# A decoder layer on one core: the value products of attention and mLSTM with probabilities as stationary weights

### Which function is being tuned?

```python
scores = jnp.einsum('bshd,bthd->bhst', q, k) * scale
attn = jax.nn.softmax(scores, axis=-1)
out = jnp.einsum('bhst,bthd->bshd', attn, v)          # attention
out = out.reshape(b, s, HIDDEN) @ Wo
...
C = qk * D                                            # mLSTM, D is zero above the diagonal
normalizer = jnp.maximum(jnp.abs(C.sum(-1, keepdims=True)), jnp.exp(-max_log_D))
h = jnp.einsum('bhst,bhtd->bhsd', C / (normalizer + EPS), vh)
```

### What was edited?

The probabilities become the weights (128x128) and the values the moving side, 33 columns wide: 32 values and a column of ones, whose result is the sum. An attention pair is still eight float32 products, but of 128x128 weights with 33 columns in place of 128x32 weights with 256 columns. An mLSTM head is three products (the block above the diagonal is left out) in place of four of 256 or 128 columns. Rows come out, so the mLSTM transposes of numerators and sums go (`turn_num`, `turn_den`), and ScalarE reads the rows straight from PSUM. Attention is divided in rows by VectorE, in two halves, and is then transposed by eight TensorE transposes and copied by ScalarE. The gate weights shrink from 128 to 64 columns, and `qk_sb` moves into the space of `hid` and `sq`. Cut to its core:

```diff
-                def av2(i):
-                    wait(pe, weighted_done, y, 2 * i + 2)
...
-                    for t, cols, part in ((0, slice(0, S), slice(0, S)), (1, slice(P, S), slice(S, 384))):
-                        for j in range(2):
...
-                            nc.tensor.matmul(ps[lo:lo + HD, 4 + i // 4, col + cols.start:col + cols.stop], ctx_sb[:, t, h, :],
-                                             weighted[:, h % 4, part], start=t == 0, stop=t == 1)
...
-                            ins = nc.tensor.matmul(ps[lo:lo + HD, 6, cols], one_col[:, i // 2, :], weighted[:, h % 4, part],
-                                                   start=t == 0 and i < 2, stop=t == 1 and i >= PAIRS - 2)
+                def av2(h):
+                    wait(pe, weighted_done, y, h + 1)
...
+                    hs, rows = rows_of(h // HB)
+                    for t, q, lo in ((0, 0, 0), (0, 1, P), (1, 1, S)):
+                        ins = nc.tensor.matmul(rows[:, q, h - hs.start, :], weighted[:, h % 4, lo:lo + P], ctx_sb[:, t, h, :],
+                                               start=t == 0, stop=t == q)
+                    ins.then_inc(av2_done.sem, 1)
...
-                        if h % 2 and h >= 3:
-                            av2(h // 2 - 1)
-                        if h == FIRST_NUM + 1:
-                            turn_num(0)
-                    av2(PAIRS - 1)
+                        if h >= 2:
+                            av2(h - 2)
+                    av2(H - 2)
+                    av2(H - 1)
...
-                    c, cols = i // 2, slice(S * (i // 4), S * (i // 4) + S)
-                    for t in range(ST):
-                        for weights, bank, lo in ((v_sb[:, t, c, :], 4 + c % 2, P // 2 * (i % 2)),
-                                                  (ones_k[:, :], 6 + c % 2, P // 2 * (1 - i % 2))):
-                            for j in range(2):
-                                ins = nc.tensor.matmul(ps[lo + HD * j:lo + HD * j + HD, bank, cols], weights,
-                                                       probs[:, i % 2, j, t, :], start=t == 0, stop=t == ST - 1)
+                    for j in range(2):
+                        h = 2 * i + j
+                        cols = slice(HX * (h % HALF), HX * (h % HALF) + HX)
+                        for q in range(ST):
+                            for t in range(ST):
+                                ins = nc.tensor.matmul(ps[:, 4 + 2 * half + q, cols], probs[:, i % 2, j, t, P * q:P * q + P],
+                                                       v_sb[:, t, h // GQ, :], start=t == 0, stop=t == ST - 1)
                     ins.then_inc(av_pair.sem, 1)
+
+                def turn_att(half):
+                    wait(pe, att_done, b, half + 1)
+                    wait(pe, p_done, b, PAIRS - 1)
+                    for c in (2 * half, 2 * half + 1):
+                        for t in range(ST):
+                            ins = nc.tensor.transpose(ps[:, half, S * (c % 2) + P * t:S * (c % 2) + P * t + P],
+                                                      att_rows[:, t, P * c:P * c + P], id_sb[:, :])
+                    ins.then_inc(attT_ready.sem, 1)
...
-                def average(c):
...
-                    nc.vector.reciprocal(arden[:, :], ps[:, 6 + c % 2, cols]).then_inc(arden_done.sem, 1)
...
+                def average(half):
...
+                    nc.vector.reciprocal(arden[:, half, :, :], rows[:, :, :, HD]).then_inc(arden_done.sem, 1)
...
+                    nc.vector.tensor_tensor(att_rows[:, :, cols].rearrange("p t (h d) -> p t h d", d=HD), rows[:, :, :, 0:HD],
+                                            bcast(arden[:, half, :, :], [P, ST, HALF, HD]), ALU.mult).then_inc(att_done.sem, 1)
```

More of the change, by code:

```diff
@@ L28 @@
 HALF = H // 2
+HX = HD + 1
+HB = 7
 GR = 2 * H
@@ L112, in decoder_layer @@
                         pairs_in=[sem(f"pairs_in{q}") for q in range(W)], base_out=Signal(sem("base_out"), 16), base_last=sem("base_last"), ready=sem("tables_ready"),
-                        free_at=Signal(sem("av2_pair"), PAIRS), down_read=Signal(sem("base_done"), ST),
+                        free_at=Signal(sem("av2_done"), H), down_read=Signal(sem("base_done"), ST),
                         all_added=[sem(f"ey_added{s}") for s in range(2)])
@@ L137, in attention_and_mlstm @@
         wo_sb = sb("wo_sb", [P, KC, D])
-        gw_hi = sb("gw_hi", [P, 2 * KC, P], F32R)
-        gw_lo = sb("gw_lo", [P, 2 * KC, P], F32R)
+        gw_hi = sb("gw_hi", [P, 2 * KC, 2 * GR], F32R)
+        gw_lo = sb("gw_lo", [P, 2 * KC, 2 * GR], F32R)
         q_stack = sb("q_stack", [98, H, S], F32R)
@@ L164, in attention_and_mlstm @@
         x_sb = sb("x_sb", [P, ST, D])
-        qk_sb = sb("qk_sb", [P, ST, QKH, HD])
-        v_sb = sb("v_sb", [P, ST, KV, HD])
+        v_sb = sb("v_sb", [P, ST, KV, HX])
         qkT_hi = sb("qkT_hi", [P, KC + 1, S], F32R)
@@ L172, in attention_and_mlstm @@
         probs = sb("probs", [P, 2, 2, ST, S])
-        arden = sb("arden", [P, S])
-        mask_sb = arden[:, 0:P]
+        arden = sb("arden", [P, 2, ST, HALF])
+        att_rows = sb("att_rows", [P, ST, D])
+        mask_sb = sb("mask_sb", [P, P])
         ones_k = sb("ones_k", [P, HD])
@@ L185, in attention_and_mlstm @@
         ctxT_lo = sb("ctxT_lo", [P, KC, S], F32R)
-        ctx_sb = sb("ctx_sb", [P, ST, H, HD])
+        ctx_raw = sb("ctx_raw", [P, ST, H, HD])
+        ctx_sb = sb("ctx_sb", [P, ST, H, HX])
         cmean = sb("cmean", [P, ST * H])
@@ L197, in attention_and_mlstm @@
         lo_sign = sb("lo_sign", [GR, 1])
-        one_col = sb("one_col", [P, GQ, HD])
         g_col = sb("g_col", [P, ST, H])
@@ L202, in attention_and_mlstm @@
         weighted = sb("weighted", [P, 4, 384])
-        denT = sb("denT", [P, S])
         mrden = sb("mrden", [P, ST, H])
-        hid = sb("hid", [P, ST, H, HD])
-        sq = sb("sq", [P, ST, H, HD])
+        hid_sq = sb("hid_sq", [P, 2, ST * H * HD])
+        hid, sq = (hid_sq[:, q, :].rearrange("p (t h d) -> p t h d", h=H, d=HD) for q in range(2))
+        qk_sb = hid_sq[:, :, :].rearrange("p a n -> p (a n)")[:, 2 * QKH * ROT:2 * QKH * ROT + ST * QKH * HD]\
+            .rearrange("p (t h d) -> p t h d", h=QKH, d=HD)
         hid_flat = hid[:, :, :, :].rearrange("p t h d -> p (t h d)")
@@ L243, in attention_and_mlstm @@
         hT = sb("hT", [P, SC, S])
-        numT = x2T[:, :, :].rearrange("p (a c) s -> p a (c s)", a=2)
         weighted_flat = weighted[:, :, :].rearrange("p a s -> p (a s)")
@@ L247, in attention_and_mlstm @@
         gw_raw = weighted_flat[:, 0:6 * KC * H].rearrange("p (k g h) -> p k g h", g=2, h=H)
-        gw_f = hT[:, :, :].rearrange("p c (a n) -> p (c a) n", n=P)
+        gw_f = hT[:, 0:2, :].rearrange("p c (a n) -> p (c a) n", n=2 * GR)
         ps = ctx.enter_context(nc.psum_tensor("ps", [P, 8, 512], F32))
@@ L273, in attention_and_mlstm @@
         av_pair = sig("av_pair", PAIRS)
-        arden_done, att_done = sig("arden_done", KC), sig("att_done", KC)
+        arden_done, att_done, attT_ready, attT_done = sig("arden_done", 2), sig("att_done", 2), sig("attT_ready", 2), sig("attT_done", 2)
         wo_ready, h_done = sig("wo_ready", ST), sig("h_done", ST)
@@ L288, in attention_and_mlstm @@
         decay_done, weighted_done = sig("decay_done", H), sig("weighted_done", H)
[L289 to L292, removed]
+        av2_done = tables.free_at
+        hid_done, tail_step = sig("hid_done", 3), sig("tail_step", 7)
         hsq_done = sig("hsq_done", 1)
@@ L319, in attention_and_mlstm @@
         FIRST_S, MAXIMA_AT = 6, 6 + H // 2
-        FIRST_NUM, FIRST_HID = 10, 13
+        FIRST_HID = 10
         RANKS_AT, PLACES_AT, SHARES_AT = 1, 3, 9
@@ L324, in scored_beside, with rows_of @@
             return range(2 * (h - FIRST_S), 2 * (h - FIRST_S) + 2) if FIRST_S <= h < MAXIMA_AT else ()
+        def rows_of(g):
+            hs = slice(HB * g, min(HB * g + HB, H))
+            n = hs.stop - hs.start
+            return hs, ps[:, 4 + g, 0:ST * n * HX].rearrange("p (t h d) -> p t h d", t=ST, d=HX)
         def qk2_bank(h):
@@ L402, in _ @@
             nc.gpsimd.memset(gb_sb[:, :], 0.0).then_inc(consts.sem, 1)
-            nc.gpsimd.memset(one_col[:, :, :], 0.0).then_inc(fills.sem, 1)
+            nc.gpsimd.memset(ctx_sb[:, :, :, HD:HX], 1.0).then_inc(fills.sem, 1)
             nc.gpsimd.memset(gw_f[:, :, :], 0.0).then_inc(fills.sem, 1)
@@ L412, in _ @@
                 nc.gpsimd.iota(no_pairs[:, j, :, 0], [[1, P]], base=N + P * j, channel_multiplier=0).then_inc(fills.sem, 1)
-            for r in range(GQ):
-                nc.gpsimd.memset(one_col[:, r, r:r + 1], 1.0).then_inc(pro.sem, 1)
+            nc.gpsimd.memset(v_sb[:, :, :, HD:HX], 1.0).then_inc(pro.sem, 1)
             pool.dma_start(x_sb[:, :, :], x_v[0]).then_inc(x_in.sem, 16)
@@ L425, in _ @@
                            no_rows.unsqueeze(1).to_broadcast([P, SPARE // P, D])).then_inc(ids_clear.sem, 16)
-            pool.wait_ge(pro.sem, 2 + GQ)
```

(146 more changed lines are left out.)

### Where does the old version spend its time?

The page is one execution under the profiler, slowest core; times in us unless marked ns, Lnnn a source line. Parts: engine busy times, 40 slices in busy tenths (PEclk is TensorE's granted clock), DMA queues, the critical chain, the costliest instruction groups (busy, mean ns, idle before and its releaser), DMA issues. The chain is left out here.

```text
span 2117.2 us, 35701 instructions
## 1 busy us (share of the span) xinstructions
PE 1875.4 (89%) x11010; PEld 1185.0 (56%) x11011; DVE 1197.4 (57%) x2474; ACT 650.4 (31%) x1358; POOL 693.2 (33%) x754
## 2 busy tenths in 40 slices
PE   3879999998989999898989989898969999999990
PEld 1456575756656575665757566574744444444440
DVE  2567766766776676677667667777442222222225
ACT  1142433324243342424333242433402222221224
POOL 3124133332413333241333324133133444444430
PEclk8789999999999999999999999999889999999995
DMA  7153242334424233442423443232233666666549
GB/s 270 44 124 104 47 117 71 87 91 95 112 58 117 66 91 91 102 112 50 117 71 87 102 96 107 51 98 61 62 135 73 150 150 169 150 122 143 90 76 330
DMA packets 151847, 226.95 MB, mean 107 GB/s; under 512 B 32448, under 2 KB 107200, under 8 KB 149056
## 3 DMA queue, kind: packets, MB, share of 16 engines
q1 hardware_dynamic: 101616, 132.94, 24.3%
q0 software_dynamic: 38336, 92.38, 18.4%
q10 hardware_dynamic: 11792, 0.61, 0.4%
HBM read 94.70 MB, written 48.83 MB: 68 GB/s over the span
## 5 line engine op out<-in xcount | busy, mean ns | idle before, releaser
L1554 PE MATMUL ps<-ug_w,rowsT 128*128 x640 | 293.3, 602 | 7.7 <-SPq L1403 4.6
L1554 PEld LDWEIGHTS ps<-ug_w,rowsT 128*128 128x128 f32 x640 | 123.1, 193 | 163.6 <-issue 163.6
L1443 POOL DMA_INDIRECT sum_rows<-y_sb,pairs x80 | 127.3, 1591 | 250.4 <-DVE y_sb L1521 129.4
L948 DVE SCALAR_TENSOR_TENSOR weighted<-ps,decay 128x384 f32<-128x384 f32 x256 | 140.2, 553 | 84.8 <-PE ps L1169 67.5
L976 DVE RECIPROCAL arden<-ps 128x256 f32<-128x256 f32 x64 | 112.5, 1758 | 132.0 <-PE ps L1300 128.4
L1043 PE MATMUL ps<-wqkv_sb,xT_sb 128*128 128x256 f32 (+1 forms) x512 | 172.4, 490 | 15.9 <-ACT maskr_sb L524 15.9
L1509 DVE SCALAR_TENSOR_TENSOR silu<-tanh,ps 128x256 f32<-128x256 f32 x80 | 33.7, 422 | 252.1 <-ACT tanh L1464 243.2
L931 DVE TENSOR_REDUCE smax<-ps 128x2 f32<-128x512 f32 x256 | 163.9, 681 | 18.1 <-PE ps L1226 18.0
L476 POOL DMA_INDIRECT routed_ids<-pair_w,pos_w x64 | 64.0, 1000 | 326.2 <-DVE pair_w L747 290.5
L641 ACT ACTIVATE probs<-ps 128x1024 f32<-128x1024 f32 x128 | 130.4, 1024 | 108.3 <-PE ps L1277 108.3
L620 ACT ACTIVATE decay<-ps,g_col 128x256 f32<-128x256 f32 x256 | 121.4, 474 | 136.8 <-PE ps L1152 87.7
(11 more groups left out here) (253 smaller groups left out, 3845.3 us busy)
## 6 DMA issues: line engine op xcount, KB each, us to landing
q_stack<-qkT_hi SPq DMA_DIRECT2D x128, 128.0 KB, 3.7
mk_stack<-ctxT_hi SPq DMA_DIRECT2D x128, 128.0 KB, 4.7
mq_stack<-qkT_hi SPq DMA_DIRECT2D x128, 128.0 KB, 2.4
ug_w<-in_expert_ug SPq DMA_DIRECT2D x16, 1024.0 KB, 6.1
xT_sb<-in_xT SPq DMA_DIRECT2D x16, 512.0 KB, 3.3
x_sb<-in_x POOLq DMA_DIRECT2D x16, 512.0 KB, 4.0
ctxT_sb<-in_ctxT POOLq DMA_DIRECT2D x16, 512.0 KB, 3.7
q_stack<-qkT_lo SPq DMA_DIRECT2D x64, 128.0 KB, 4.4
```

What stands on the lines that cost most here:

```text
L948: nc.vector.scalar_tensor_tensor(weighted[:, h % 4, :], ps[:, qk2_bank(h), 0:384], SCALE, decay[:, h % 2, :], ALU.mult, ALU.mult).then_inc ...
L1443: pool.indirect_dma_start(out=sum_dram, out_offset=bass.IndirectOffsetOnAxis(ap=tables.pairs[:, m, 0:1], axis=0), in_=y_sb[:, m % W, :], i ...
L1554: ins = nc.tensor.matmul(ps[:, 2 + k % 2, :], rowsT[:, k % 2, c, :], ug_w[:, bass.ds(slot, 1), c, :].rearrange("p o n -> p (o n)"), start= ...
```

### How fast was the old version?

| | before |
|---|---|
| median of 3 runs | 2119.73 us (2117.14 to 2122.27) |
| profiled execution, its time / its span | 2118.84 us / 2117.2 us |
| granted TensorE clock, mean (1 is full) | 0.954 |
| TensorE matmul (PE) | 1875.4 us, 89% |
| TensorE weight load (PEld, overlaps PE) | 1185.0 us, 56% |
| VectorE (DVE) | 1197.4 us, 57% |
| ScalarE (ACT) | 650.4 us, 31% |
| GpSimd (POOL) | 693.2 us, 33% |

### What did the forecast say?

It took TensorE to bound the bodies: 7.0 (attention) plus 5.0 (mLSTM) less 2.6 (waits filled) plus 0.4 (new wait), given as 9 to 9.5 us per sequence, 145 over sixteen, taken as 138: 2258 us, between 2195 and 2295.

### What happened to the run time?

Run time went up by 22.8%.

The kernel after takes 2599.16 us against 2117.72 us, both medians of eight runs: 481 us slower. One of the eight runs of the kernel before took 6390.11 us; over the fast runs alone the kernel after takes 1.228 times as long (95% interval 1.226 to 1.230).

The account below looks back on a forecast made before the run.

Parts of the forecast that it names:

- 16 instructions from 1024.35 to 1026.23, 0.118 us each: Spacing of the router's product (128x128 float32 weights, 16 columns), taken as the price of each new value product in both stages.
- the direction: Whole kernel: slower, with a chance of 0.90, against 0.07 for faster and 0.03 for no change.
- 7.0 for the products: Attention value products: a pair goes from 1.00 to 1.88 us, a sequence from 8.0 to 15.0 us, 7.0 more.
- 0.4 for a wait: Attention: about 0.4 us per sequence returns as a wait for the first exponential, where transposes of numerators and sums stood.
- 5.0 us per body: mLSTM value products: six instructions per head, 0.71 us; a sequence goes from 6.3 to 11.3 us, 5.0 more.
- 2.6 us fall into waits: Longer value products fill most of TensorE's waits for VectorE's weighted product (1.6 us per sequence) and the maxima (1.4 us).
- busy almost without a gap: In the bodies TensorE is the limit, busy almost without a gap, while VectorE and ScalarE are not.
- buys nothing: VectorE's saving in reciprocals lies beside TensorE's work and so gains no time.
- 9 to 9.5: Net added time per sequence, in us, after waits are filled; 145 us over sixteen sequences.
- 138: Added time for the whole kernel in us, taken below 145 because some waits elsewhere shrink too.
- the rivals: Strongest: narrow products at 0.06 us, two instructions sharing a weight load, about 2095 us; faster 0.07, no change 0.03.

### Why was the prediction wrong?

**The main cause: the granted clock.** With the probabilities as weights, TensorE streams 33 columns for each 128x128 weight load, and it is granted half its clock for about 67 of the 123 us of a body (from 1016 to 1083 us in the profile, clock 0.50, TensorE busy 29.00 of 29.00 us in the mLSTM part of it). With the same loads and instructions but up to 132 columns streamed in each product, the 33 read four times over, the clock stayed up (0.966 in the mean, where it was 0.761) and the kernel took 2173.35 us instead of 2599.16: 426 of the 481 us are the clock. The wide form in one of the two products alone gave 2420.36 us (mLSTM wide) and 2343.38 us (attention wide), so either narrow product holds the clock down by itself, in nearly every body. Only these two widths were run: whether the columns behind each load or the share of time in which columns stream decides was not tested.

**The step that failed: "16 instructions from 1024.35 to 1026.23, 0.118 us each".** The prediction priced the new products by the router's product, which has the same 128x128 weights and few columns. That row is a burst of 2 us between wide products and runs at full clock (1.00). The prediction carried its spacing into a stage made up of such products, and took the clock for given: the sum has no term for it, and neither has its range (2195 to 2295 us). The trace of the kernel before held the other price too: where the last sequences drain, the same 16 instructions of the router's product take 1554.42 - 1550.99 = 3.43 us, 0.214 us each, at a granted clock of 0.50 (two lines of the timeline, then the stretch, whose granted clock is the third number from the end):

```profile
1550.99 3.60 PE L1073 MATMUL ps<-rw_sb,x2T 128*128 128x16 f32 x16 [1.10 <-ACT x2T L551]
1554.42 3.76 PE L1107 MATMUL ps<-x2T,su_sb 128*128 128x256 f32 x8
...
1551.00:1554.40 3.40, 3.40 (x16) 3.40 (x17) 0.00 (x0) 0.00 (x0) 0.00 (x0) 0.50 0.04 13
```

At half clock a product takes 0.204 us in attention and 0.19 us in mLSTM, and the products around them slow down too: an attention pair's score products, which the change doesn't touch, take 1.00 us at half clock and 0.56 at full.

Mean of the fifteen bodies in each trace, in us, from the starts of the stages on TensorE:

| stage | before | after | 132 columns in both |
|---|---|---|---|
| mLSTM heads, to the first attention score | 30.8 | 39.8 | 29.5 |
| attention, to the end of the last pair | 15.1 | 34.9 | 19.8 |
| the rest | 46.6 | 48.5 | 46.6 |
| body | 92.5 | 123.2 | 95.9 |

**What was right: the direction, and why it is slower even at full clock.** Before, the four column groups of 32 worked side by side: an attention pair's 16 instructions took 1.00 us, 0.063 us each, though one of 256 float32 columns on the whole array takes 0.216 us (eight of the shared expert's in 1.73 us). The Trainium skill's page "TensorE: Matmul & The Clock Gate", in "Part 3: Packing small matmuls — row/col tiling", says that products in separate column groups run concurrently; the trace agrees. The change gave that up for 128x128 loads with 0.108 to 0.113 us each at full clock. So attention loses 4.7 us per body with 132 columns (5.1 us between bodies without a dip of the clock, 14.3 and 19.4); the prediction had 7.4, 7.0 for the products and 0.4 for a wait.

**A term that was mis-sized: mLSTM.** The prediction added 5.0 us per body there and let 2.6 us fall into waits. At full clock six products take 0.59 us, 0.098 us each and not 0.118, so the value products of a body cost 9.4 us instead of 6.3, 3.1 more. Four of the ten transposes that went had stood in this stage (0.41 us). In one body of the kernel before and one of the kernel with 132 columns in both products, from the first head to the first attention score:

```profile
1044.90:1075.40 30.50, 24.86 (x240) 17.82 (x239) 21.96 (x54) 14.02 (x40) 4.73 (x5) 1.00 0.08 15
...
985.90:1015.50 29.60, 27.14 (x203) 24.88 (x202) 22.67 (x57) 13.79 (x42) 4.15 (x5) 1.00 0.09 16
```

TensorE is busy 2.3 us longer and idle 3.2 us less, so the stage is 0.9 us shorter (1.3 in the means above). The prediction had taken TensorE to be busy almost without a gap in the bodies; in these heads it sat idle for 5.6 of 30.5 us, and the change used more of that than the 2.6 us allowed for. The waits for VectorE's weighted products, 22.9 and 8.7 us over 14 bodies before, were 7.9 and 0.2 us; the wait for the row maxima on their way into the query stack was 14.1 us instead of 20.1. Value products that come one head at a time, not two, may be why the waits shrank; that is argued from the order of the code and was not run.

**What VectorE saves in reciprocals "buys nothing", said the prediction, and that was nearly right.** The reciprocals fell from 112.5 to 8.2 us in all. TensorE's wait for the normalised rows at the end of a body went from 13.4 us over 14 bodies to 0.6 with the clock held, under 1 us per body; that the shorter division is the reason was not tested by itself.

**The sum.** With 132 columns the change costs 58 us (2173.35 against 2115.69 us for the kernel before beside it), where the prediction had 138. Its own terms, 7.0 + 5.0 - 2.6 + 0.4, make 9.8 us per sequence and not the 9 to 9.5 it gives; that slip, like the mis-sized terms, is small beside the 426 us of the clock. At a clock that is held the forecast would have been 80 us too slow.

### What carries over to other kernels?

A spacing read from a short burst holds for that burst's clock only: before it is carried into a stage of its own kind, look at the granted clock and at all places where the instruction runs, its slowest too, and give the half clock a place among the rivals where many weights meet few columns. TensorE that is busy all the time can still be at half speed; compare the granted clock of the stretch, then the time of products that weren't touched. Where narrow products must stay, streaming more columns behind each load can be free; here it was worth 426 us. And small outputs side by side in column groups can beat full-width weights with few columns.

### What did the runs show of the hardware?

A busy engine did not get its clock. In the kernel after the granted clock was 0.50 for 29.00 us with TensorE busy for all 29.00 us of them. The Trainium skill's page "TensorE: Matmul & The Clock Gate", in "Why this matters for your kernels", names idle gaps between bursts as what takes the clock back to half; that is not the whole of it here, since the narrow products held it at half without a gap. Waits may start a fall, but do not explain it: with 132 columns in both products the clock dipped (0.63 over 3 us) behind waits of 0.98 and 0.81 us where attention starts in four of fifteen bodies, and passed waits of 0.97 and 0.81 us at 1.00 in another. With 33 columns in attention it fell at that place in every body. Behind the dip it came back in the next pair; with 33 columns it stayed down to the end of attention.

Columns were free. At full clock the first attention pair's 16 products took 1.80 us with 33 columns and 1.82 us with 132, and an mLSTM head's six 0.59 us with either. Through a long row of attention pairs with 132 columns TensorE's weight loads were busy 16.00 of 16.00 us, so the load, and not the stream, most likely sets the spacing between those widths. And the clock came back quickly: with narrow mLSTM heads ahead of it, the first attention pair with 132 columns took 3.11 us, the next 1.72 us.
